# Token attention: the row of maxima added for two steps at once by four products in 32 rows

**Profile.** One profiled execution on the slowest core, in us unless ns is written; L12 is line 12 of the kernel. 1 busy time (PEld: TensorE's weight loads), 2 busy tenths in 40 slices (PEclk: granted clock), 3 DMA queues, 4 the chain that ended last, 5 costly groups with the idle time before them and its releaser, 6 DMA issues.

```text
span 2451.3 us, 34108 instructions
## 1 busy us (share of the span) xinstructions
PE 2287.7 (93%) x12918; PEld 1434.3 (59%) x12918; DVE 1509.6 (62%) x2293; ACT 1106.9 (45%) x2365; POOL 1062.9 (43%) x780
## 2 busy tenths in 40 slices
PE   6999999989988999999999999999899789979998
PEld 3333343367754555554655555787666657768887
DVE  6778678457744666665666676722344566565556
ACT  1567657733322444443344444332321467643323
POOL 2446546624443788884578786333301122100000
PEclk8899999999999999999999999999899899989999
DMA  6454333232110011112010111254300601020001
GB/s 127 120 98 87 73 68 74 64 90 48 1 18 1 11 15 15 15 28 44 1 15 11 15 15 20 78 159 103 86 2 25 154 24 45 1 65 14 1 1 35
DMA packets 137613, 114.21 MB, mean 47 GB/s; under 512 B 74501, under 2 KB 114931, under 8 KB 137065
## 3 DMA queue, kind: packets, MB, share of 16 engines
q1 hardware_dynamic: 100297, 111.08, 16.7%
q0 software_dynamic: 36864, 0.15, 4.3%
q10 hardware_dynamic: 288, 0.79, 0.2%
HBM read 85.99 MB, written 13.39 MB: 41 GB/s over the span
## 4 chain that ended last, share of the span: by engine, by line
PE 73%; DMA 11%; DVE 8%; ACT 4%; issue 2%; SPq 2%; POOL 0%; ACTq 0%; DVEq 0%; POOLq 0%
PE PS L128 70%; DMA adj<-e_EE,e_IX 8%; SPq L154 2%; PE PS L1248 1%; DVE a_MX L741 1%; DVE c_MX L1896 1%; ACT a_P L847 1%; DVE g_SS L132 1%; DMA a_KS<-a_KL 1%; DMA a_r<-a_RQ 1%; PE PS L360 1%; DVE c_AC L132 1%; DVE g_st L1339 0%; ACT g_SS L1433 0%; PE PS L361 0%
## 5 line engine op out<-in xcount | busy, mean ns | idle before, releaser
L353 POOL DMA_INDIRECT adj<-e_EE,e_IX x256 | 416.9, 1629 | 400.8 <-DMA adj<-e_EE,e_IX 345.9
L1896 DVE TENSOR_REDUCE c_MX<-PS 128x2 f32<-128x1024 f32 x256 | 313.0, 1222 | 176.2 <-PE PS L128 176.2
L132 POOL TENSOR_TENSOR c_AC<-c_AC,c_P 128x1024 f32<-128x1024 f32 x145 | 364.3, 2513 | 77.6 <-DVE c_AC L132 70.5
L1993 ACT ACTIVATE c_P<-PS 128x1024 f32<-128x1024 f32 x256 | 252.0, 1026 | 214.8 <-PE PS L128 214.8
L741 DVE TENSOR_REDUCE a_MX<-PS 128x2 f32<-128x1024 f32 x256 | 303.2, 1219 | 55.3 <-PE PS L128 54.2
L847 ACT ACTIVATE a_P<-PS 128x512 f32<-128x512 f32 x512 | 270.6, 601 | 87.2 <-PE PS L128 86.4
L128 PE MATMUL PS<-c_P,c_VV 128*64 128x512 f32 x1024 | 247.7, 605 | 0.0
L137 POOL TENSOR_SCALAR e_EQ<-e_KR,e_KC 128x128 bf16<-128x128 f32 x256 | 162.8, 636 | 159.4 <-DMA e_KR<-adj_key 121.5
L128 PE MATMUL PS<-a_QS,a_KS 64*128 64x512 f32 x512 | 194.3, 461 | 20.9 <-ACT a_P L847 8.8
L128 PEld LDWEIGHTS PS<-a_QS,a_KS 64*128 64x128 f32 x512 | 84.1, 189 | 172.2 <-ACT a_P L847 96.8
L128 PE MATMUL PS<-a_KS,a_QS 48*128 48x512 f32 x512 | 171.3, 477 | 10.0 <-DMA a_QS<-a_QH 4.8
(11 more groups left out here) (496 smaller groups left out, 4589.7 us busy)
## 6 DMA issues: line engine op xcount, KB each, us to landing
e_KR<-adj_key SPq DMA_DIRECT2D x64, 256.0 KB, 3.9
f_W<-in_L_ffn_w SPq DMA_DIRECT2D x16, 1024.0 KB, 7.5
c_RB<-c_r SPq DMA_DIRECT2D x58, 128.0 KB, 2.8
g_FB<-in_fside_1x16xSxS SPq DMA_DIRECT2D x8, 616.0 KB, 8.6
a_QS<-a_QH SPq DMA_DIRECT2D x32, 128.0 KB, 3.9
adj<-e_zt SPq DMA_DIRECT2D x16, 256.0 KB, 4.2
adj<-e_EE,e_IX POOLq DMA_INDIRECT x256, 3.2
d_AJ<-adj SPq DMA_DIRECT2D x8, 512.0 KB, 9.0
```

Source lines behind the costliest of these rows:

```text
L132: return v.e.tensor_tensor(o, a, b, op)
L353: g.e.indirect_dma_start(self.adj, bass.IndirectOffsetOnAxis(ap=self.IXE[:, k:k + 1], axis=0), self.EE[:, k:k + 1], None, compute_op=ALU.a ...
L1896: v.e.reduce_max(MX[:, w % 2, :, qt, kh], bank(0, 2).rearrange("p (h n) -> p h n", h=2), AX, negate=True).then_inc(*smax_dve.up())
L1993: s.e.activation(PB[t % NP][:, :, :].rearrange("p h n -> p (h n)"), bank(2 + 2 * (t % 2), 2), ACT.Exp, scale=0.125).then_inc(*st_act.up())
```

**Starting point.**

| what | value |
|---|---|
| time, median of 3 runs (lowest to highest) | 2444.74 us (2443.32 to 2446.77) |
| profiled execution, from its first to its last instruction | 2451.3 us |
| TensorE (PE) busy, share of that span | 2287.7 us, 93% |
| VectorE (DVE), ScalarE (ACT), GpSimd (POOL) busy | 1509.6, 1106.9, 1062.9 us |
| four kinds of products in `st`, 512 of each | 102.9, 101.9, 101.5, 101.8 us |
| 512 products of `s` | 119.6 us |
| 1024 products of `pv` | 247.7 us |
| 256 exponentials of `st`, mean of one | 252.0 us, 1026 ns |
| 256 reductions to maxima, mean of one | 313.0 us, 1222 ns |

**Computes.**

```python
def _attn_block(q_src, k_src, v_src, Wq, Wk, Wv, Wo, bo):
    q = _split_heads(q_src @ Wq)
    k = _split_heads(k_src @ Wk)
    v = _split_heads(v_src @ Wv)
    dots = jnp.einsum('bhid,bhjd->bhij', q, k) * SCALE      # SCALE = 64 ** -0.5
    attn = jax.nn.softmax(dots, axis=-1)
    out = jnp.einsum('bhij,bhjd->bhid', attn, v)
    out = out.transpose(0, 2, 1, 3).reshape(q_src.shape[0], q_src.shape[1], INNER)
    return out @ Wo + bo
```

**Patch.** The products with the row of maxima move from the end of each step to the head of every couple of steps, where they open the sums in all four banks. There are four of them, in 32 rows each, instead of two pairs in 64 rows: rows 0 and 32 of `MR` hold the first head's maxima, rows 64 and 96 the second head's. They come by four DMAs for each unit instead of two. At the head of a couple TensorE waits for the row of maxima and for all four banks; the other products no longer open a sum.

```diff
                 pe.wait_ge(kl_dve, 2 * P + kt // 4 + 1)
-                bank_free(bk)
-                bank_free(bk + 1)
+                if kt % 2 == 0:
+                    pe.wait_ge(m_in[w % 2], 4 * (w // 2 + 1))
+                    for step_bank in range(2, 6):
+                        bank_free(step_bank)
+                    for h in range(2):
+                        for i in range(2):
+                            rows = slice(64 * h + 32 * i, 64 * h + 32 * i + 32)
+                            mm(pe, bank(2 + 2 * i + h), ON[rows, :], MR[w % 3][rows, :], True, False)
                 for i, (left, right) in enumerate(((KH[P % 2][:, cols], QH[w % 3]), (KH[P % 2][:, cols], QL[w % 3]),
-                                                   (KL[P % 2][:, cols], QH[w % 3]), (ON[:, :], MR[w % 3]))):
-                    if i == 3:
-                        pe.wait_ge(m_in[w % 2], 2 * (w // 2 + 1))
+                                                   (KL[P % 2][:, cols], QH[w % 3]))):
                     for h in range(2):
                         rows = slice(64 * h, 64 * h + 64)
-                        ins = mm(pe, bank(bk + h), left[rows, :], right[rows, :], i == 0, i == 3)
+                        ins = mm(pe, bank(bk + h), left[rows, :], right[rows, :], False, i == 2)
...
-                for h in range(2):
-                    dma(sp, MR[w % 3][64 * h:64 * h + 1, :],
+                for r in range(4):
+                    h = r // 2
+                    dma(sp, MR[w % 3][32 * r:32 * r + 1, :],
                         mdram[w % 2][4 * h:4 * h + 4, :].rearrange("j q -> (j q)").rearrange("(o n) -> o n", o=1)).then_inc(
```

**Forecast.** TensorE was taken to bound token attention. Saved slots of 29 us less 26 us of row-height switches left 3 us of gain; with small terms about 2 us less, 2443 us, range 2422 to 2462.

**Outcome.** Run time went up by 0.97%.

The changed kernel took 2471.4 us (median of four runs, 2467.9 to 2474.86) beside 2444.85 us for the kernel before. The ratio is put at 1.0097, with a 95% interval of 1.0073 to 1.0122, so 0.0097 x 2444.85 = 23.7 us slower, between 18 and 30 us by the interval (the medians alone differ by 26.6 us).

A forecast was written before the change was run, and what follows sets the result against it.

The forecast's parts named there:

- the four products run side by side: At the head of each couple, four 32-row products run together, saving one 0.23 us slot per couple, 29 us in all.
- The way named as the strongest to the slower side: Four 32-row products run only two at a time, switches paid on top: 2471 us at worst, about 2463 with part hidden.
- 64 to 32 rows and back are two switches: In every couple, TensorE's new order changes row height twice, 128 x 2 switches in all, expected to cost 26 us.
- a switch costs 0.1 us: Each change of product row height on TensorE adds about 0.1 us to the 0.23 us step, 26 us in all.
- a saved slot is worth 0.23 us: One TensorE slot of 0.23 us goes per couple of steps, 128 x 0.23 = 29 us in all.
- a loss, too, is partly swallowed in 57.0 us of waits for VectorE's maxima: Where couples wait for VectorE's maxima (57.0 us in 63 waits), TensorE's gain or loss is partly swallowed.
- The small terms: At the head, the 2.3 us wait for the row of maxima may grow about 1 us; waiting for four banks is free.

**Why the prediction was wrong.**

The main cause: each couple of steps saves one slot of 0.23 us on TensorE and pays two switches of row height, from 64 to 32 rows and back, of 0.2 us each. The steps around the group of four take 0.44, 0.43 and 0.34 us; where the height stays the same such steps take 0.33, 0.23 and 0.23 us. So, with the saved slot taken off, TensorE needs 2.36 instead of 2.18 us from one head's coarse scores to those behind the couple: 0.18 us more for each of 128 couples, 23 us in its timeline. The kernel became 23.7 us slower (1.0097 times, 1.0073 to 1.0122), and the stage itself 18.6 us longer in the traces; that 23 and 23.7 us lie so close is in part chance. With the same head in 64 rows, and so without the switches, the kernel took 1.0009 times the time of before (0.9994 to 1.0024), with all the new waits and transfers still in it.

- **That the four products run side by side: right.** Four in 32 rows took 0.51 us from first start to last end, and a second group of four right behind the first added 0.24 us. The way named as the strongest to the slower side, that only two of them run at a time, did not happen; the 2463 to 2471 us given for it, which lay above the forecast's own range, come near the measured time by chance.

- **That 64 to 32 rows and back are two switches: right. That a switch costs 0.1 us: wrong, and this is the step that failed.** The prediction read from the kernel before 0.35 us at the entry to one 128-row product and 0.33 us behind the first 64-row pair, and took each for a whole switch. They are the two halves of one: in the rows of these runs a switch delays the first product in the new height by 0.1 us, and then the product behind that one by another 0.1 us. The 0.33 us was no entry, but the second half behind one. The kernel before showed both halves at a single switch, in a row next to the ones that were read; the entry, from 1102.91 to 1103.26 us, is 0.35 us, and then two 128-row products take 1103.83 - 1103.26 = 0.57 us instead of 2 x 0.23, as the row behind them shows:

```profile
1103.83 0.40 PE L128 MATMUL PS<-c_XF,c_WS 128*128 128x512 f32 x1
```

  So the sum should have been 128 x (2 x 0.2 - 0.23) = 22 us slower instead of 3 us faster. As a dose: with the fourth products of the kernel before in 32 rows, four switches in every couple and nothing else, the time rose by 83 us, 0.16 us a switch in the time and 0.2 us in the timeline. And with the group of four issued twice in a row the second group added 25 us, about one slot for each couple, so products in 32 rows are not slow in themselves.

- **Where the two halves come from** shows in the weight loads (PEld) of the changed kernel:

```profile
1108.37 0.19 PEld L128 LDWEIGHTS PS<-c_MR,c_ON 32*128 32x128 f32 x4 [0.24 <-issue]
1108.81 0.19 PEld L128 LDWEIGHTS PS<-c_QH,c_KH 64*128 64x128 f32 x2 [0.24 <-issue]
1108.92 0.19 PEld L128 LDWEIGHTS PS<-c_QL,c_KH 64*128 64x128 f32 x2
1109.15 0.19 PEld L128 LDWEIGHTS PS<-c_QH,c_KL 64*128 64x128 f32 x2
```

  In a run of one height the weights of the next pair load while the pair ahead streams: the load at 1109.15 us begins with the product of the pair before it, 0.23 us ahead of its own at 1109.38. At a switch the load begins only with its own product (loads at 1108.37 and 1108.81, products at 1108.38 and 1108.81 us, each load behind 0.24 us in which nothing loads). The next load then begins 0.11 us later and takes 0.19 us, so its product cannot follow after 0.23 us. That the load waits for the array to empty fits this, but no run took that apart. The Trainium skill, TensorEngine Tiling (Array Packing), Key Properties, says that changing the tiling mode, and not just the tile, drains TensorE. The trace agrees in that each change costs 0.2 us and the load behind it starts late; the emptying itself is not seen there.

- **That a saved slot is worth 0.23 us: too high here.** With one pair in 64 rows at the head, which takes the slot away and switches nothing, the kernel was 9 us faster (0.9962 times, 0.9939 to 0.9985), not 29. TensorE then waited longer for VectorE's maxima: from 770 to 1530 us it stood idle for 30.5 us instead of 7.1. Behind two of these waits, of 2.03 and 1.85 us, its clock fell to the lower level for a while (0.66 of full over 5 us, 0.83 over 10 us), which is the smaller loss, an estimated 3.4 us. So even four products without any switch would probably have brought about a third of the 29 us only. The prediction named the swallowing by these waits, but put no number on it for a gain.

- **That a loss, too, is partly swallowed in 57.0 us of waits for VectorE's maxima: true only in part.** The 57.0 us are idle time of the weight loads, mostly while products still ran; the products themselves stood idle for the maxima for 6.5 us in the kernel before. So there was little room for a loss to hide in, and 18.6 of the 23 us came through.

- **The small terms: right.** The wait for the row of maxima rose from 2.3 to 3.8 us, once. The wait for four banks at the head showed no cost.

**What to carry to other kernels.**

Count the changes of row height, at 0.2 us each in this kernel, against the slots of 0.23 us that products on fewer rows save: one group of four between two 64-row products loses. By these numbers two slots saved by groups that stand together would about pay for the two changes; no run tried that. When a row of the timeline shows a delay at a change, look at the product behind it too before taking the delay for the whole price. And where another engine arrives almost as late as the one that is relieved, time the same order with the work simply left out: that run shows how much the saving can bring (here 9 us instead of 29).

**What the runs showed of the hardware that was not expected.**

- Four products of 32 rows and 512 columns into four banks run in the time of two of 64 rows, a slot of 0.24 us at the full clock (two groups in a row took 0.67 us, one 0.43 us).
- A product that starts late because of a short wait can pay twice, too: with the group brought forward, ahead of the coarse scores, these stood 1.83 us apart; the second came 0.09 us late, as it waited for VectorE's maximum of the first, and its successor another 0.09 us (0.42 us instead of 0.33). Bringing the group forward saved a switch, and this took the gain away.
- Work taken from TensorE can cost clock: in the trace with the slot removed, the slowest of seven runs, a wait of 2.03 us was followed by a stretch in which the granted clock was 0.66 over 5 us and pairs followed each other after 0.43 us instead of 0.23. It cost less than the longer waits themselves.
